# The closing stage of a mixture-of-experts block: the experts' rows added by DMA onto the shared output in SBUF

### What is the reference?

```python
x = x + _layernorm(_L0_attn_ref(_layernorm(x), ...))          # a Mamba block, 16 batches x 256 tokens x 256
x = x + _layernorm(_L0_ffn_ref(_layernorm(x), ...))

def _L0_ffn_ref(hidden_states, ...):                           # 64 experts, top 6, F = 176, shared F = 352
    ...
    eo = jnp.einsum('ecf,edf->ecd', jax.nn.silu(g) * u, w_down)
    gathered = eo[se, pos_c] * (sw * valid.astype(sw.dtype))[:, None]
    y = jnp.zeros_like(x).at[st].add(gathered).reshape(B, S, D)
    return y + _shared_swiglu(hidden_states, sh_gate, sh_up, sh_down)
```

### What does the change do?

GpSimd now issues two accumulating DMAs per batch, which add the batch's 256 rows of `y_rows[0]`, and then of `y_rows[1]`, onto `hT_all` in SBUF. The second waits for the landing of the first, since both add to the same bytes. The first is issued three batches ahead and the second two. The buffers `yb`, `rest` and `cacc`, the loads into `yb` and the sums on GpSimd and VectorE are gone; moments and normalization read `hT_all`. Eight semaphores in place of four count the landings.

```diff
-YB = 4
+YB = 8
+AHEAD = 3
...
-            for b in range(YB):
-                load_y(b)
             for b in range(NB):
-                if b + YB < NB:
-                    load_y(b + YB)
                 store_out(b)
...
-            def total(b):
-                pool.wait_ge(ld_y[b % YB], (b // YB + 1) * 32)
-                if b >= FB:
-                    need(pool, "y_acc", b - FB, 1)
-                y = yb[b % YB]
-                pool.tensor_tensor(rest[b % FB][:], y[:, 0], y[:, 1], ALU.add).then_inc(S["y_sum"], 1)
-
-            total(0)
-            total(1)
+            def add_rows(b, q):
+                need(pool, "s_keep", b)
+                if q:
+                    pool.wait_ge(ld_y[b % YB], (b // YB) * 32 + 16)
+                pool.dma_start(hT_all[:, :, bass.ts(b, SEQ)], y_rows[q][bass.ts(b, SEQ), :].rearrange("(t p) d -> p t d", p=P),
+                               accum_op=ALU.add).then_inc(ld_y[b % YB], 16)
+
+            for b in range(AHEAD):
+                add_rows(b, 0)
+            for b in range(AHEAD - 1):
+                add_rows(b, 1)
             for b in range(NB):
                 cols = bass.ts(b, TPB)
                 need(pool, "y_acc", b)
...
-                if b + 2 < NB:
-                    total(b + 2)
+                if b + AHEAD < NB:
+                    add_rows(b + AHEAD, 0)
+                if b + AHEAD - 1 < NB:
+                    add_rows(b + AHEAD - 1, 1)
...
-                    f(cn[b % FB][:, t], cacc[b % FB][:, t], ACT.Identity, bias=c_nc[:, at:at + 1],
+                    f(cn[b % FB][:, t], hT_all[:, t, bass.ts(b, SEQ)], ACT.Identity, bias=c_nc[:, at:at + 1],
...
             def combine(b):
-                need(dve, "y_sum", b)
-                need(dve, "s_keep", b)
-                if b >= FB:
-                    need(dve, "y_cn", b - FB)
-                c = cacc[b % FB]
-                v.tensor_tensor(c[:], rest[b % FB][:], hT_all[:, :, bass.ts(b, SEQ)], ALU.add).then_inc(S["y_acc"], 1)
-                need(dve, "y_acc", b, 1)
+                dve.wait_ge(ld_y[b % YB], (b // YB + 1) * 32)
                 cols = bass.ts(b, TPB)
-                moments(("y_acc", b), 1, lambda t: c[:, t], c_st[b % 2], c_mv[:, cols, :], c_ve[:, cols], c_nm[:, cols])
+                moments(("y_acc", b), 0, lambda t: hT_all[:, t, bass.ts(b, SEQ)], c_st[b % 2], c_mv[:, cols, :], c_ve[:, cols],
+                        c_nm[:, cols])
```

More of the change, by code:

```diff
@@ L89 @@
     scalar=dict(e_xTa=1, e_silu=2, e_eoa=2, s_silu=2, s_keep=1, y_cn=TPB),
-    vector=dict(e_xTv=1, e_meta=2, e_hid=3, e_eov=1, s_hid=2, y_acc=7, y_fin=1),
-    gpsimd=dict(y_sum=1, y_rs=3),
+    vector=dict(e_xTv=1, e_meta=2, e_hid=3, e_eov=1, s_hid=2, y_acc=6, y_fin=1),
+    gpsimd=dict(y_rs=3),
 )
@@ L226, in build @@
         experts.close()
-        yb = [sbb(f"yb{i}", [P, 2, TPB, DM]) for i in range(YB)]
-        rest, cacc, cn = ([sbb(f"{n}{i}", [P, TPB, DM]) for i in range(FB)] for n in ("rest", "cacc", "cn"))
+        cn = [sbb(f"cn{i}", [P, TPB, DM]) for i in range(FB)]
         fin = [sbb(f"fin{i}", [P, TPB, DM]) for i in range(2)]
@@ L462, in _ @@
             load_down(NE - 1, NE // 2 - 1, 1)
[L464 to L469, removed]
             def store_out(b):
```

### Where does the old version spend its time?

How to read it: one execution, slowest core, us unless ns; L and a number is a source line. 1 busy time by engine, 2 the same in 40 slices (tenths; PEclk the granted TensorE clock), 3 DMA queues, 4 the chain that set the end, 5 groups by cost and what they waited for, 6 DMA issues and landing times.

```text
span 1148.9 us, 22794 instructions
## 1 busy us (share of the span) xinstructions
PE 1067.2 (93%) x5889; PEld 818.9 (71%) x5890; DVE 633.5 (55%) x1846; ACT 566.5 (49%) x1263; POOL 712.7 (62%) x634
## 2 busy tenths in 40 slices
PE   6999999499999999898999999999999999999981
PEld 5788888388888877785666666666666667666761
DVE  4788999499999973313333443332333343433297
ACT  5987888288888855322323333332332233332143
POOL 3223268278888787770736876764583875765586
PEclk9999999799999998998999999999999999999895
DMA  9999999993222223334969998996897998997655
GB/s 328 396 383 385 355 303 297 303 305 117 87 76 84 79 87 119 129 127 133 216 132 196 221 217 205 209 229 134 190 178 178 202 235 187 204 219 119 129 170 178
DMA packets 145765, 230.90 MB, mean 201 GB/s; under 512 B 16032, under 2 KB 114464, under 8 KB 145568
## 3 DMA queue, kind: packets, MB, share of 16 engines
q1 hardware_dynamic: 103872, 168.88, 46.3%
q0 software_dynamic: 41824, 61.21, 27.5%
HBM read 91.58 MB, written 138.44 MB: 200 GB/s over the span
## 4 chain that ended last, share of the span: by engine, by line
PE 68%; SPq 16%; DVE 4%; issue 4%; POOL 3%; DMA 2%; ACT 2%; DVEq 0%; POOLq 0%; ACTq 0%
PE bank L681 47%; SPq L382 16%; PE bank L977 8%; PE bank L684 6%; PE bank L982 6%; DMA x_rows<-we_all 1%; POOL x_rows L553 1%; PE bank L698 1%; DVE c_st L1328 1%; POOL c_rs L667 0%; PE bank L703 0%; DVE cacc L1625 0%; DVE fin L1634 0%; DVE acc L1352 0%; DMA yb<-y_rows 0%
## 5 line engine op out<-in xcount | busy, mean ns | idle before, releaser
L624 POOL DMA_INDIRECT y_rows<-eo,rowid x220 | 341.0, 1550 | 207.2 <-issue 94.8
L681 PE MATMUL bank<-xgT,we_all 128*128 128x384 f32 (+1 forms) x1104 | 299.5, 426 | 4.0 <-DVE xgT L1567 3.1
L553 POOL DMA_INDIRECT x_rows<-hx,slot_i x192 | 199.9, 1041 | 74.7 <-issue 53.9
L681 PEld LDWEIGHTS bank<-xgT,we_all 128*128 128x128 f32 x1104 | 176.6, 188 | 94.4 <-issue 8.4
L681 PE MATMUL bank<-xT,win 128*128 128x256 f32 x640 | 152.9, 387 | 0.1
L1576 DVE TENSOR_TENSOR hid<-sg,bank 128x512 f32<-128x512 f32 x64 | 44.0, 688 | 176.7 <-PE bank L681 176.7
L681 PEld LDWEIGHTS bank<-xT,win 128*128 128x128 f32 x640 | 119.0, 194 | 15.4 <-issue 0.8
L1279 ACT ACTIVATE eo<-bank,wrow 128x256 f32<-128x256 f32 x128 | 53.8, 471 | 135.6 <-PE bank L982 114.3
L1352 DVE SCALAR_TENSOR_TENSOR acc<-bank,convp,acc 128x253 f32<-128x253 f32 (+2 forms) x288 | 116.1, 471 | 3.8 <-ACT acc L1111 3.8
L977 PE MATMUL bank<-we_all,hid 128*128 128x256 f32 x440 | 106.3, 381 | 2.0 <-DVE eo L1597 2.0
L977 PEld LDWEIGHTS bank<-we_all,hid 128*128 128x128 f32 x440 | 83.9, 191 | 28.1 <-issue 2.4
(11 more groups left out here) (203 smaller groups left out, 1770.5 us busy)
## 6 DMA issues: line engine op xcount, KB each, us to landing
x_rows<-we_all SPq DMA_DIRECT2D x64, 642.0 KB, 19.3
xg<-x_rows SPq DMA_DIRECT2D x64, 481.5 KB
we_all<-in_we SPq DMA_DIRECT2D x64, 368.0 KB
x_rows<-we_all SPq DMA_DIRECT2D x64, 321.0 KB
y_rows<-we_all SPq DMA_DIRECT2D x2, 4864.0 KB, 36.4
we_all<-in_we SPq DMA_DIRECT2D x64, 128.0 KB
yb<-y_rows SPq DMA_DIRECT2D x32, 256.0 KB, 3.3
we<-in_we SPq DMA_DIRECT2D x128, 48.0 KB
```

Of the source, the lines that this page charges most:

```text
L553: pool.indirect_dma_start(x_rows, bass.IndirectOffsetOnAxis(ap=slot_i[f % HRING][:, k:k + 1], axis=0), hx[f % HRING][:, k // TOPK, :], Non ...
L624: pool.indirect_dma_start(y_rows[par], bass.IndirectOffsetOnAxis(ap=idx[:, j:j + 1], axis=0), src[:, j, :], None, bounds_check=YROWS - 1, ...
L681: return nc.tensor.matmul(out, lhsT, rhs, start=first, stop=last)
```

### What were the times without the change?

| | us |
|---|---|
| median of 3 runs | 1147.33 (1145.23 to 1150.87) |
| the profiled execution's own time | 1150.65 |
| span of the profiled execution | 1148.9 |
| PE busy | 1067.2 (93%) |
| POOL busy | 712.7 (62%) |
| DVE busy | 633.5 (55%) |
| ACT busy | 566.5 (49%) |

### Faster or slower?

Run time went up by 2.1%.

The changed kernel takes 1171.66 us in the median (1170.29 to 1175.07) against 1147.21 us before in the same comparison: ratio 1.0213, 95% interval 1.0189 to 1.0237. The profiled execution took 1171.87 us and its span is 1170.2 us, 21.3 us longer than the span before. The two spans are compared in the following.

The account below looks back on a forecast made before the run. The prediction took a loop of landing, moments, GpSimd's operations and issues to bound the closing rounds: 15 x 1.6 = 24 us more, plus some 4 us at the start, less 0.7 us, about +27 us; 1175 us, range 1160 to 1196.

Parts of the forecast that it names:

- The turn as the bound: Closing stage: two rounds can't be shorter than landing, moments, GpSimd's three operations and two issues; 5.05 us a round, before 3.43.
- Landing: Adding DMAs on GpSimd's queue: 5.5 us for 256 KB, two back to back, from 4.8 us for 128 KB scatters.
- GpSimd's time in an issue: GpSimd issuing each adding DMA: 0.8 us with 256 rows, against 0.59 us for direct DMAs of a few bytes.
- The sum of the turn: Two closing-stage rounds: landing 5.5, moments 1.4, GpSimd's three operations 1.6, two issues 1.6; 10.1 us in all.
- The first batch about 4 us later: Start of the closing stage: the first batch waits for two landings in a row, so starts some 4 us later.
- The tail 0.7 us shorter: After the last batch's start: VectorE's removed sum gives back 0.7 us.
- The way to a faster kernel: Closing stage: cheap, fast DMAs keep the loop from binding, rounds shrink to 2.8 us; about 1142 us; faster given 0.06.
- The forecast of +27 us: Whole kernel: 24 us more from rounds, first batch some 4 us later, tail 0.7 us back; about +27 us.

### Why was the prediction right, and which of its terms were off?

The main cause of the slower time is a turn of dependent work that the change brings in: the second adding DMA for batch b + 2 is issued by GpSimd only after it has worked on the moments of batch b, and VectorE can start on batch b + 2 only when it has landed. Two rounds take one such turn. In the trace one turn of the middle of the stage is 9.78 us: 3.05 us from the start of the moments to the first issue, 2.46 us for GpSimd's two issues, 4.27 us from there to the landing and the next moments. Rounds grew from 3.43 to 4.82 us, 15 of them make 21.0 of the 21.3 us between the two spans. Issuing the same adds one batch earlier took the rounds to 3.93 us and the ratio to the kernel before from 1.0213 to 1.0098; exchanging the two issues of a round put it at 1.041. The adds are the same in all three. Before the change VectorE was busy for 35.84 of 37.17 us of these rounds, so the 0.69 us sum that the change takes off it lay on the engine that set the pace; with the turn setting the pace VectorE was busy for 21.08 of 50.00 us, and waited 47.9 us for landings in the stage.

The length of the turn is that of adding DMAs. With plain copies in their place (the sum is left out) the landing was 3.2 in place of 5.2 us, an issue 0.74 in place of 1.23 us, a turn 7.21 us, and the ratio 1.0026. The Trainium skill, DMA: Bandwidth & Descriptors, SWDGE vs HWDGE vs iDMA, says that a DMA which accumulates can be issued from GpSimd only; here all 32 are, at 1.23 us each. By that rule, the sums taken off the engines have to come back as GpSimd's issuing; the trace agrees, as GpSimd's two issues of 2.46 us replace a sum of 1.27 us there and one of 0.69 us on VectorE.

Point by point:

- **The turn as the bound, forecast at 5.05 us a round:** right. The mean was 4.82 us. The seven turns of the stage were 9.5 to 10.4 us for two rounds, the last four of them 9.78 to 9.92 us.
- **Landing, estimated at 5.5 us for 256 KB:** 5.2 us in the median over first and second adds alike; in the turn of 9.78 us the second add landed about 5.5 us after its issue began on GpSimd.
- **GpSimd's time in an issue, estimated at 0.8 us:** the mis-sized term. It measured 1.23 us. The estimate went up from 0.59 us for a DMA of a few bytes, and an add of 256 rows cost twice as much.
- **The sum of the turn, 5.5 + 1.4 + 1.6 + 1.6 us = 10.1 us:** close by luck, since two errors offset each other. It counted the second issue twice, as the landing is measured from that issue on and holds it, and each issue was too small. With its own terms counted once it would have been 0.8 + 5.5 + 3.0 = 9.3 us; with those measured it is 1.23 + 5.5 + 3.05 = 9.78 us.
- **The first batch about 4 us later:** 2.6 us in the span; from the stage's first DMA, which started 0.8 us earlier than before, to the first batch it went from 6.9 to 10.3 us.
- **The tail 0.7 us shorter:** 2.2 us. The removed sum is 0.7 of it. From the last moments to the last residual sum it took 0.4 us longer than before, and what follows the start of that sum was 1.9 us shorter (5.3 us before, 3.4 us after); why is open.
- **The way to a faster kernel, landings within 2.5 us, issues of 0.5 us and rounds of 2.8 us:** not met. With plain copies issued one batch earlier, landings of 3.6 us and issues of 0.74 us, rounds were 3.21 us and the ratio 0.998. VectorE's sum, 0.69 us a round, was gone there too, and a round was 0.2 us shorter than before. GpSimd was busy for 22.48 of 29.75 us there and waited for landings and for the shared expert's output besides; no single engine filled the round.

The forecast of +27 us compares with 24.5 us between the medians and 21.3 us between the profiled spans; the account above is of the spans.

What stays open: how much of an add's longer landing is the addition and how much its packets on GpSimd's queue (272 for an add, 80 for a copy). Loads on SyncE's queue with 272 packets landed in 3.3 us, which speaks for the addition and doesn't show it. What VectorE's removed sum would have been worth by itself, with GpSimd's work as it was, wasn't tried, and neither were adds issued more than one batch earlier.

### What carries over to other kernels?

When a sum moves from an engine into a DMA, follow the buffer from the issue to the landing and back to the next issue: if the issuing engine also does work that waits for the landing, divide the whole turn by the number of batches in flight, and compare that with the round as it is. Look further ahead before anything else (one batch more took the loss from 24 to 12 us here), and price the issues on the engine that makes them: here they bound next, with GpSimd's work at 4.06 us a round. Where two adds onto the same bytes follow each other, as here, the first should be issued so early that it has landed when the second's turn comes; with the two issues of a round exchanged it hadn't, and the ratio went to 1.041.

### What did the runs show of the hardware?

- A direct adding DMA of 256 KB from HBM onto SBUF cost GpSimd 1.23 us to issue and landed in 5.2 us; as a plain copy from the same engine 0.74 and 3.2 us.
- By the packet counts of GpSimd's queue it went in 272 packets, the plain copy in 80, for the same bytes.
- The DMA engines' busy share came out at 1.06 over 40 us in the kernel with the adds issued one batch earlier, and at 0.90 over 50 us in the changed kernel, though the latter was not held by them: with the same adds issued earlier the DMA engines moved 189 in place of 157 GB/s. A share near 1 in such a stage is no proof of a bound.
- GpSimd's row of an issue ended some 4 us before its data had landed. The Trainium skill, Perfetto Trace Analysis, Per-instruction lifecycle, says that the profiler ends such an instruction when its descriptors have been generated and not when the data have moved; the trace agrees, with 1.23 us for the row and 5.2 us to the landing.
